# Cosine attention, first batch: when the weights are split, and which engine squares

**Profile.** How to read it: one execution, slowest core, us unless ns; L and a number is a source line. 1 busy time by engine, 2 the same in 40 slices (tenths; PEclk the granted TensorE clock), 3 DMA queues, 4 the chain that set the end, 5 groups by cost and what they waited for, 6 DMA issues and landing times. The chain is left out here.

```text
span 4539.2 us, 70998 instructions
## 1 busy us (share of the span) xinstructions
PE 3988.8 (88%) x24296; PEld 2402.1 (53%) x24408; DVE 3214.7 (71%) x4707; ACT 2260.9 (50%) x3512; POOL 1823.0 (40%) x1341
## 2 busy tenths in 40 slices
PE   4888888868995899999999999999977888789999
PEld 1544444546894333333333333333326777679998
DVE  4666666553223677777777777777768999879998
ACT  1545445566662555555555555555542222245554
POOL 1000000036304655555555555555314555434444
PEclk9999999989996899999999999999988999989999
DMA  3222222232321000000000000000010000000000
GB/s 73 30 34 33 31 30 30 44 136 82 103 77 52 5 5 6 6 6 6 5 5 5 5 5 5 5 5 4 1 51 15 0 0 0 1 24 8 8 8 8
DMA packets 87457, 108.77 MB, mean 24 GB/s; under 512 B 14529, under 2 KB 59585, under 8 KB 86593
## 3 DMA queue, kind: packets, MB, share of 16 engines
q1 hardware_dynamic: 78994, 88.34, 8.4%
q0 software_dynamic: 8192, 16.79, 1.3%
HBM read 41.13 MB, written 37.75 MB: 17 GB/s over the span
## 5 line engine op out<-in xcount | busy, mean ns | idle before, releaser
L1718 ACT ACTIVATE c_probs<-c_ps_scores,c_shift,c_key_scale 128x512 f32<-128x512 f32 x1024 | 740.6, 774 | 661.4 <-PE c_ps_scores L1774 661.4
L449 DVE TENSOR_REDUCE a_neg_max<-a_ps_max 128x1 f32<-128x384 f32 (+3 forms) x704 | 428.5, 638 | 265.2 <-PE a_ps_max L580 261.2
L1551 POOL TENSOR_TENSOR c_square<-c_raw 128x512 f32<-128x512 f32 x256 | 287.7, 1124 | 801.7 <-ACT c_raw L1731 801.5
L1774 PE MATMUL c_ps_scores<-c_queries,c_keys 64*128 64x512 f32 x2048 | 580.6, 644 | 15.1 <-issue 15.1
L1788 PE MATMUL c_ps_out<-c_probs,c_v 128*64 128x512 f32 x2048 | 554.7, 620 | 1.2 <-DVE c_outT L1681 1.1
L1558 POOL TENSOR_TENSOR c_inverse<-c_norm,c_power 128x8 f32<-128x8 f32 x256 | 554.4, 2166 | 0.6 <-DVE c_norm L1641 0.6
L1675 DVE RECIPROCAL c_rsum<-c_ps_sum 128x512 f32<-128x512 f32 x128 | 429.8, 3358 | 139.0 <-PE c_ps_sum L1798 137.7
L1774 PEld LDWEIGHTS c_ps_scores<-c_queries,c_keys 64*128 64x128 f32 x2048 | 154.3, 185 | 373.5 <-ACT c_probs L1718 206.3
L511 ACT ACTIVATE a_probs<-a_ps_st 128x768 f32<-128x768 f32 x256 | 207.5, 811 | 284.8 <-PE a_ps_st L593 284.8
L2066 POOL TENSOR_TENSOR d_expd<-d_expd,d_total 128x1024 f32<-128x1024 f32 x128 | 244.7, 1912 | 233.9 <-DVE d_total L2107 233.9
L578 PE MATMUL a_ps_max<-a_heads_k,a_heads_q 128*128 128x128 bf16 (+3 forms) x992 | 270.0, 310 | 69.9 <-DVE a_neg_max L449 37.1
(11 more groups left out here) (277 smaller groups left out, 8509.5 us busy)
## 6 DMA issues: line engine op xcount, KB each, us to landing
a_heads_q<-a_parts_q SPq DMA_DIRECT2D x192, 64.0 KB
a_heads_k<-a_parts_k SPq DMA_DIRECT2D x192, 64.0 KB
b_sorted_rows<-b_nothing SPq DMA_DIRECT2D x46, 256.0 KB, 3.1
b_w_in<-b_sorted_rows SPq DMA_DIRECT2D x46, 256.0 KB, 2.8
routed_given<-b_w_in SPq DMA_DIRECT2D x46, 256.0 KB, 2.0
out_dram<-x_rows SPq DMA_DIRECT2D x64, 64.0 KB, 1.5
b_w_in<-in_w_W SPq DMA_DIRECT2D x1, 2048.0 KB, 10.0
b_w<-in_w_W SPq DMA_DIRECT2D x8, 256.0 KB
```

The lines of the kernel that those rows point to most:

```text
L449: nc.vector.tensor_reduce(neg_max[:, qt, h:h + k], ps_max[:, u % 2, 0:k * cols].rearrange("p (h c) -> p h c", c=cols), AX.X, ALU.max, nega ...
L1551: nc.gpsimd.tensor_tensor(square[i % 2][:, :], raw[i % RAWS][:, :], raw[i % RAWS][:, :], ALU.mult).then_inc(square_ready, 1)
L1718: nc.scalar.activation(probs[pair % 2][:, kt, odd, :], ps_scores[:, 2 * half + odd, :], ACT.Exp, bias=shift[:, h:h + 1], scale=key_scale[p ...
L1774: last = mm(ps_scores[:, 2 * half + odd, :], keys[par][own, pair, kt * P:(kt + 1) * P], queries[par][own, pair, :], start=True, stop=True)
```

**Timings so far.**

| What | Value |
|---|---|
| median of 3 runs | 4541.85 us (4541.81 to 4542.22) |
| profiled execution, its own time | 4541.16 us |
| its span in the trace | 4539.2 us |
| busy: TensorE / VectorE / ScalarE / GpSimd | 88% / 71% / 50% / 40% |
| stage starts (first loads of weights issued) | 1403.10 us |
| piece 0 of batch 0 is turned / piece 8 is turned | 1439.49 us / 1473.70 us |
| first score matmuls (third pass) | 1505.75 us |
| TensorE's granted clock 1440 to 1471 us, 1471 to 1483 us, 1483 to 1501 us | 0.50, 0.69, 0.56 of full |
| one make of a piece at clock 0.50, from its first matmul to ScalarE's copy | 1433.70 to 1435.38 us |
| ScalarE's copy of a piece out of PSUM | 0.60 us |

**Task.**

```python
qkv = x @ w_qkv                                   # x: normalised rows, w_qkv: 128 x 3072
q, k, v = jnp.split(qkv, 3, axis=-1)              # then split into 16 heads of 64
qn = q / jnp.maximum(jnp.linalg.norm(q, axis=-1, keepdims=True), EPS)
kn = k / jnp.maximum(jnp.linalg.norm(k, axis=-1, keepdims=True), EPS)
scale = jnp.exp(jnp.minimum(logit_scale, MAX_LOG_SCALE))
attn = jax.nn.softmax(jnp.einsum('bhid,bhjd->bhij', qn, kn) * scale, axis=-1)
out = jnp.einsum('bhij,bhjd->bhid', attn, v)      # heads joined, then:
return out @ w_out + b_out
```

**Patch.** The split of the weights moves from behind the normalising of batch 0 to the start of VectorE's first pass, ahead of the adding of the gathered rows. In passes without exponentials (the first two, 18 pieces) ScalarE squares the piece out of the PSUM bank, ahead of its copy, and GpSimd doesn't.

```diff
--- before.py
+++ after.py
@@ -1543,7 +1543,7 @@
                         if after is not None and s == NORMALISE_STEP + 1:
                             add_bias(after)
                         made, summed = piece(after, b, s + LEAD), piece(after, b, s + 1)
-                        if made:
+                        if made and bb is not None:
                             _, i, seen = made
                             pool.wait_ge(raw_ready, seen + 1)
 
@@ -1568,6 +1568,8 @@
                     return lambda t: X[:, bass.ds(TILES * b + t, 1), :].rearrange("p o d -> p (o d)")
 
                 def step(after, b, bb, old, par):
+                    if b is None and bb is None and old is None:
+                        prepare_weights()
                     for s in range(STEPS):
                         summed, p = piece(after, b, s + 1), s // 2
                         if s % 2 == 0 and pair_of(bb, old, p - 2):
@@ -1592,8 +1594,6 @@
 
                             above_zero(dve, xnT_made, after)
                             ln.normalise(nc, dve, rows_of(after), xn, after)
-                            if b is None:
-                                prepare_weights()
                         if after is not None and s == TURN_STEP:
                             low, high = xnT[1 - par][1], xnT[1 - par][0]
                             dve.wait_ge(xnT_high_ready, after + 1)
@@ -1728,6 +1728,10 @@
                             act.wait_ge(tile_made, seen + 1)
 
                             above_zero(act, turned, seen - RAWS + 1)
+                            if bb is None:
+
+                                above_zero(act, norm2_ready, seen - 1)
+                                nc.scalar.activation(square[i % 2][:, :], ps_front[:, :], ACT.Square).then_inc(square_ready, 1)
                             nc.scalar.activation(raw[i % RAWS][:, :], ps_front[:, :], ACT.Copy).then_inc(raw_ready, 1)
                         if bb is not None:
                             exponentials(bb, 1 - par, s, 1)
```

**Estimate beforehand.** It took chains between engines to set the pace before the third pass, with no engine full; gains of 1 + 9 + 0.7 + 0.8, about 11.5 us, gave 4530.3 us, range 4524.5 to 4534.5.

**Effect.** New time over old: 0.9962, so close to no change.

The change takes a median of 4523.70 us (six runs, 4519.25 to 4534.69) against 4541.97 us before (six runs beside it, 4541.81 to 4543.17). The ratio is 0.9962, with a 95% interval of 0.9949 to 0.9974: faster by 18.3 us.

The account below looks back on a forecast made before the run.

Parts of the forecast that it names:

- The forecast's opening: Before the third pass: no engine is full and chains between engines set the pace.
- The split: First pass, VectorE: put ahead of the gathered rows it still waits for the last load, so about 1 us, not 6.
- The first turn: Before the eight positions: the first power no longer stands behind a second square, under 1 us.
- The eight positions with gathers: Second pass: without GpSimd's square 3.1 us a position, 24.8 us in place of 34.2, bringing about 9 us.
- the term for the second half of that pass: Second pass, second half: longer hold of the shared bank eats most of the shorter chain, 0 to 2 us.
- The strongest way to the other side: If the chain runs through the bank, ScalarE's second reading delays each of 18 makes some 0.62 us; about 4553 us.

**Why the prediction was right and where it was too small.**

The forecast was 4530.3 us, 11.5 us faster, with a range down to 4524.5; measured were 4523.70 us, 18.3 us faster, 0.8 us beyond the range (the ratio of 0.9962 on the 4541.85 us that the forecast started from gives 4524.6 us, at its edge). Direction and main mechanism were right, one term of the sum was far too small.

The main cause of the gain is GpSimd's time. In the second pass it had to gather, square and raise to a power in each position, 3.9 to 4.3 us with no gap but the gathers' issue; with the square moved this fell to 2.9 to 3.4 us. The forecast's opening, that no engine is full there, was wrong: GpSimd was busy for 32.48 of the 34.21 us of these eight positions. Its sum still took GpSimd as the limit. The run that left the squares on ScalarE but gave GpSimd squares of constant data, which no engine waits for, lost 13.9 us of the 20.0 us gained on that chip (4534.92 us against 4521.05 and 4541.09): the eight positions took 32.85 us in place of 23.93, and the half behind them 31.17 in place of 26.09, there in part through a lower clock (0.61 and 0.84).

Point by point:

- The split was to bring about 1 us, since the last load lands late and the adding of rows then has to follow the split. That is how it went: the first make came 1.9 us earlier in the stage (26.34 and not 28.27 us behind its start), 2.0 us with the split moved alone in the whole stretch. The rest is size: the split's low part took 2.29 us and not the 3.23 us it took beside GpSimd's bias add.
- The first turn was to gain under 1 us because the first power no longer stands behind a second square: 1.03 us.
- The eight positions with gathers were to take 3.1 us each, 24.8 in all, held by GpSimd's gather and power and nearly as much by the bank that ScalarE reads twice. They took 23.94 us, 10.3 less than before. (Of the turns before, said to come every 3.8 to 4.7 us, the last took 5.28; the sum of 34.2 us holds.) In the first three the bank set the pace (2.82 and 2.83 us from turn to turn), then GpSimd did (2.78 to 3.43 us).
- The step that failed is the term for the second half of that pass (from the ninth piece turned to the first scores), "0 to 2 us", with the reason that the longer hold of the bank eats most of the shorter chain. It measured 7.04 us (25.01 in place of 32.05). The bank does set the pace there after the change, as the reason says. But the only price that the forecast had for the bank's turn was at the low clock of the old profile, with a make of 1.68 us, and the clock rose: a mean of 0.66 before and 0.93 after. At the high clock the bank's turn is 2.14 us for a piece and not 2.82. An estimate along four profiles with the squares on ScalarE (24.05 us at 1.00 to 28.26 us at 0.68) gives 30.6 us for this half at 0.50, which is 1.4 below before and would have been inside the term.
- The same term left out that GpSimd's squares cost time in that half too: with squares of constant data put back on GpSimd it took 31.17 us, some 2.0 above that line at the same clock. VectorE's operations were longer there: busy for 18.57 us with 49 instructions, against 15.69 with as many in the change (17.90 with 48 before). How the price of the squares divides between GpSimd's time, the longer chain and VectorE's operations was not separated in that half.

The Trainium skill has a rule that fits these longer operations, in "SBUF — State Buffer", section "Who interferes with whom": a VectorE instruction with two inputs in SBUF contends with a GpSimd instruction that reads SBUF. The trace agrees: the scaling of a piece, with both inputs in SBUF, takes 1.53 us beside a square of GpSimd and 0.69 us clear of it.

The clock by itself is not the cause of the gain. With TensorE kept busy by matmuls of zeros, the kernel before ran at a mean clock of 0.95, and its eight positions with gathers took 34.21 us, unchanged; the half behind them gained 1.5 us. With the squares on ScalarE the eight positions took 23.9 us at clocks of 0.63, 0.70 and 0.79 alike. In the half behind them the clock counts, and more once the square has left GpSimd: 28.26 us with the squares moved alone, at a clock of 0.68, 26.09 us in a second profile of the change at 0.84, 25.01 us in the first at 0.93, and 24.05 us with TensorE kept busy at 1.00. So of the 7.0 us in that half some 3.8 are the squares at nearly the old clock (32.05 at 0.66 to 28.26 at 0.68), and some 3.2 the clock, which an execution may get or not. Taken in the other order the shares differ: the high clock brings 1.5 us with the squares still on GpSimd, and moving them at the high clock 6.5 (30.54 to 24.05). Each figure is from one profile.

The strongest way to the other side, that the second reading of the bank would push every make back with nothing returned, did not happen: at the low clock the bank's turn is 2.82 us, below the 3.9 us that GpSimd took before.

Left open: one of the six runs took 4534.69 us, 15 us above the fastest, and no trace of it exists. A low clock explains some 4 us of such a spread (28.26 against 24.05 us in the last half) and the start of the stage, between 1400.08 and 1404.79 us in eight profiles, some 5 more; the rest is unexplained. What sets the moments at which the clock rises is not shown.

**What to carry to other kernels.**

Add up what an in-order engine does in one position of a pipeline, its issue gaps included: if the sum equals the position, that engine binds, and an operation moved from it pays until the next limit is reached: here eight squares of 1.05 us brought 10.3 us, and the bank's turn of 2.82 us was nearly reached. An idle copy of the moved operation, which nothing waits for, tells the engine's time from the length of the chain, apart from what it lengthens on another engine. Don't price the stretch behind such a change at the clock that the old profile showed: here it was 0.50 over the eight positions in the three profiles with long positions (matmuls of zeros apart), and 0.63 to 0.79 in three with short ones.

**What the runs showed of the hardware.**

- A power is dear on GpSimd even on a small tile: of 128x8 it takes 1.66 us in most of the second pass (2.17 us on average over the kernel), of 128x4 1.0 us, where an add of 128x4 takes 0.20 us and a square of 128x512 1.05 us.
- A GpSimd operation lengthens VectorE's beside it, and the reverse: the split's low part 3.23 us beside a bias add and 2.29 us without, the bias add 2.10 us beside the split and 1.27 us without. VectorE's adding of gathered rows (four instructions) took 2.79 us where a square of GpSimd fell into it, and 1.13 us beside a power alone.
- Operations of ScalarE that follow each other overlap a little: the square takes 0.60 us, the copy of the same PSUM bank starts 0.49 to 0.50 us after it, and the copy of another bank 0.48 us after that.
- The clock differs between executions of one program: over the second half of the second pass its mean was 0.93 and 0.84 in two profiles of the change. Matmuls of zeros into an unused bank held it at means of 0.95 to 1.00 in the second pass. The median of the change was 4517.06 us with them and 4523.70 us without, on different chips and with ratios whose intervals overlap.
